# A gated recurrence and feed-forward layer: layer norms moved to ScalarE, and the recurrence reordered on GpSimd and VectorE

**Trace summary.** One profiled execution on the slowest core, in us unless ns is written; L12 is line 12 of the kernel. 1 busy time (PEld: TensorE's weight loads), 2 busy tenths in 40 slices (PEclk: granted clock), 3 DMA queues, 4 the chain that ended last, 5 costly groups with the idle time before them and its releaser, 6 DMA issues. The chain is left out here.

```text
span 1067.0 us, 13783 instructions
## 1 busy us (share of the span) xinstructions
PE 946.0 (89%) x4880; PEld 728.0 (68%) x4880; DVE 641.0 (60%) x1032; ACT 412.6 (39%) x725; POOL 343.2 (32%) x202
## 2 busy tenths in 40 slices
PE   3129999889899999898899999988899999999998
PEld 3127656777788766587688866677688875678886
DVE  7987653698456852678636864478835765232223
ACT  2406454222234555333233654333222555433331
POOL 7540011565440001365542001256544000254441
PEclk9559989899899989999899998999999998999999
DMA  9001213322222210522221220421222221122321
GB/s 280 32 1 40 47 35 112 107 63 85 90 89 72 61 41 2 188 79 70 89 81 49 81 66 18 150 97 60 89 78 78 72 52 41 50 89 94 102 80 42
DMA packets 33548, 81.37 MB, mean 76 GB/s; under 512 B 5648, under 2 KB 5648, under 8 KB 32400
## 3 DMA queue, kind: packets, MB, share of 16 engines
q1 hardware_dynamic: 33472, 80.41, 24.5%
HBM read 63.35 MB, written 4.19 MB: 63 GB/s over the span
## 5 line engine op out<-in xcount | busy, mean ns | idle before, releaser
L373 POOL TENSOR_TENSOR gu_lo<-raw_gu,gu_hi 128x1024 fp32r<-128x1024 f32 x64 | 153.2, 2394 | 589.4 <-ACT gu_hi L487 589.4
L913 PE MATMUL ps<-h_hi,gu_hi 128*128 128x512 f32 x512 | 205.6, 402 | 5.0 <-DVE gsil L867 5.0
L914 PE MATMUL ps<-h_lo,gu_hi 128*128 128x512 f32 x512 | 202.4, 395 | 0.0
L915 PE MATMUL ps<-h_hi,gu_lo 128*128 128x512 f32 x512 | 202.3, 395 | 0.0
L805 DVE TENSOR_REDUCE mx<-ps 128x1 f32<-128x512 f32 (+3 forms) x256 | 112.5, 484 | 74.3 <-PE ps L1006 73.6
L591 ACT ACTIVATE act_hi<-prod 128x512 fp32r<-128x512 f32 x64 | 40.4, 632 | 253.3 <-DVE prod L872 253.3
L867 DVE SCALAR_TENSOR_TENSOR gsil<-th,ps 128x512 f32<-128x512 f32 x64 | 43.3, 677 | 141.0 <-ACT th L587 141.0
L545 ACT ACTIVATE e_row<-ps 128x512 f32<-128x512 f32 (+1 forms) x192 | 90.8, 521 | 92.5 <-PE ps L1026 91.7
L377 POOL TENSOR_TENSOR wd_lo<-raw_d,wd_hi 128x512 fp32r<-128x512 f32 x64 | 94.1, 1470 | 90.4 <-ACT wd_hi L493 90.4
L913 PEld LDWEIGHTS ps<-h_hi,gu_hi 128*128 128x128 f32 x512 | 97.1, 190 | 30.2 <-DVE gsil L867 9.0
L915 PEld LDWEIGHTS ps<-h_hi,gu_lo 128*128 128x128 f32 x512 | 96.6, 189 | 22.7
(11 more groups left out here) (156 smaller groups left out, 1630.5 us busy)
## 6 DMA issues: line engine op xcount, KB each, us to landing
raw_gu<-w_gu_dram SPq DMA_DIRECT2D x64, 512.0 KB, 3.3
raw_d<-w_down_dram SPq DMA_DIRECT2D x64, 256.0 KB, 3.0
x_sb<-x_dram SPq DMA_DIRECT2D x16, 256.0 KB, 3.6
vT<-ctxT_dram SPq DMA_DIRECT2D x4, 1024.0 KB, 8.9
q_st<-q_st SPq DMA_DIRECT2D x16, 256.0 KB, 2.9
k_st<-k_st SPq DMA_DIRECT2D x16, 256.0 KB, 2.9
out_dram<-base SPq DMA_DIRECT2D x16, 256.0 KB, 2.1
q_st<-q_lo SPq DMA_DIRECT2D x32, 64.0 KB, 2.0
```

Of the source, the lines that this page charges most:

```text
L373: pool.tensor_tensor(gu_s[f % 2][1][:], raw_gu[f % 2][:], f32(gu_s[f % 2][0][:]), ALU.subtract).then_inc(gu_lo, 1)
L913: pe.matmul(dst, w_hi, m_hi, start=start, stop=False)
L914: pe.matmul(dst, w_hi, m_lo, start=False, stop=False)
L915: return pe.matmul(dst, w_lo, m_hi, start=False, stop=stop)
```

**Timings so far.**

| | before |
|---|---|
| time, median of 3 runs | 1065.28 us (1063.98 to 1066.85) |
| span of the profiled execution | 1067.0 us |
| TensorE busy | 946.0 us, 89% of the span |
| VectorE busy | 641.0 us, 60% |
| ScalarE busy | 412.6 us, 39% |
| GpSimd busy | 343.2 us, 32% |
| mean granted clock of TensorE | 0.933 |

**Task.**

```python
x = x + jnp.tanh(g_xattn[0]) * _wkv_recurrence(w, u, _layernorm(x), ctx)   # k = normed x, v = ctx
x = x + jnp.tanh(g_ffn[0]) * _ffn(_layernorm(x))
# recurrence, per column and row t:  y = (p + e^(u+k) v) / (q + e^(u+k));  p, q decay by e^w and add e^k v, e^k
# _ffn: causal attention with 16 heads gives mod = 0.1 * tanh(attn @ A);
#       gate = silu(h @ W_in.T + mod * (h @ A) @ B);  out = residual + (gate * (h @ W_up.T)) @ W_down.T
```

**Change tried.** ScalarE applies both layer norms, as `x * rstd + (-mean * rstd)`. VectorE now keeps the negative mean, and GpSimd makes the added term with one more multiply of four columns (`norm_add`, `hn_add`) behind the power operation. The first norm stands at the end of ScalarE's step 1, the second at the end of step 14. GpSimd does the next batch's work first in a step and the two weight subtractions behind it; a product is done one step after its reciprocal. VectorE's recurrence is cut into pieces: the q scan stands between gsil and prod, the p scan and the first weighting behind act_lo; in the following step the second weighting and the first half of the reciprocal stand between gsil and prod, and the other half behind act_lo. A block starts every second step, so the recurrence lasts from step 2 to step 10. Rows are transposed back two in a step, in steps 11 and 12. No DMA is moved.

```diff
-KEYS_AT, SCANS_AT, RECIP_AT = [2, 3, 5, 6], [3, 4, 6, 7], [(3, 4), (5, 5), (6, 7), (8, 8)]
-Y_AT, NORM2_AT = 9, 13
+NORM1_AT, KEYS_AT, SCANS_AT, RECIP_AT = 1, [2, 4, 6, 8], [3, 5, 7, 9], [4, 6, 8, 10]
+ROWS_AT, NORM2_AT = (11, 12), 13
@@ GpSimd
                 pool.tensor_tensor(rstd[:], var_eps[:], minus_half[:], ALU.pow).then_inc(rstd1, 1)
+                pool.wait_ge(rstd1, 2 * n + 1)
+                pool.tensor_tensor(norm_add[:], neg_mean[:], rstd[:], ALU.mult).then_inc(rstd1, 1)
...
                 pool.tensor_tensor(hn_scale[:], var_both[:], minus_half[:], ALU.pow).then_inc(scale2, 1)
+                pool.wait_ge(scale2, 2 * n + 1)
+                pool.tensor_tensor(hn_add[:], neg_meanb[:], hn_scale[:], ALU.mult).then_inc(scale2, 1)
...
                 for f in range(NF):
+                    if not last:
+                        if f == 1:
+                            rstd_of_x(b + 1)
+                        for cb in range(DB):
+                            if f == RECIP_AT[cb] + 1:
+                                product(b + 1, cb)
+                            if f == SCANS_AT[cb]:
+                                weigh_values(b + 1, cb)
+                        if f == NORM2_AT + 1:
+                            scales_of_x1(b + 1)
                     if f + 2 < NF:
                         low_gu(b, f + 2)
                     if f + 1 < NF:
                         low_d(b, f + 1)
@@ ScalarE
+            def norm1_apply(n):
+                act.wait_ge(rstd1, 2 * n + 2)
+                if not isinstance(n, int) or n > 0:
+                    act.wait_ge(hnT_ps, n * DB)
+                for tb in range(TB):
+                    op = act.activation(norm[:, tb, :], x_sb[:, tb, :], ACT.Identity, scale=rstd[:, tb:tb + 1], bias=norm_add[:, tb:tb + 1])
+                op.then_inc(xn_rdy, 1)
...
                     if not last and f in KEYS_AT:
                         kexp_step(b + 1, KEYS_AT.index(f))
+                    if not last and f == NORM1_AT:
+                        norm1_apply(b + 1)
+                    if not last and f == NORM2_AT + 1:
+                        norm2_apply(b + 1)
@@ VectorE
                     dve.scalar_tensor_tensor(gsil[:], ...).then_inc(gsil_rdy, 1)
+                    if not last:
+                        n = b + 1
+                        for cb in range(DB):
+                            if f == SCANS_AT[cb]:
+                                scan_q(n, cb)
+                            if f == RECIP_AT[cb]:
+                                values_in(n, cb)
+                                recips(n, cb, 0)
+                        if f - 1 in ROWS_AT:
+                            residual1(n, 2 * ROWS_AT.index(f - 1) + 1)
...
                     dve.tensor_tensor(act_s[f % 2][1][:], ...).then_inc(act_lo, 1)
                     if not last:
                         if f == 0:
                             norm1(n)
                         for cb in range(DB):
                             if f == SCANS_AT[cb]:
+                                scan_p(n, cb)
+                                weights(n, cb)
+                            if f == RECIP_AT[cb]:
+                                recips(n, cb, 1)
+                            if f == KEYS_AT[cb]:
+                                keys(n, cb, False)
+                        if f - 1 in ROWS_AT:
+                            x1_stats(n, 2 * ROWS_AT.index(f - 1) + 1)
+                        if f in ROWS_AT:
+                            residual1(n, 2 * ROWS_AT.index(f))
+                            x1_stats(n, 2 * ROWS_AT.index(f))
                         if f == NORM2_AT:
                             norm2(n)
@@ TensorE
-                    if not last and Y_AT <= f < Y_AT + TB:
-                        rows_y(b + 1, f - Y_AT)
+                    if not last and f in ROWS_AT:
+                        rows_y(b + 1, 2 * ROWS_AT.index(f))
...
                     if f >= 1:
                         down(f - 1)
+                    if not last and f in ROWS_AT:
+                        rows_y(b + 1, 2 * ROWS_AT.index(f) + 1)
```

More of the change, by code:

```diff
@@ L37 @@
 DGE_SCRATCH = 1024
-DVE_OWN_PER_BATCH = 42
+DVE_OWN_PER_BATCH = 52
 E_AT = [0, 640, 1024, 512]
@@ L134, in flamingo_layer @@
         bn6 = place("bn6", [P, TB, 6], F32)
-        mean = place("mean", [P, TB], F32)
+        neg_mean = place("neg_mean", [P, TB], F32)
+        norm_add = place("norm_add", [P, TB], F32)
+        hn_add = place("hn_add", [P, TB], F32)
         var = place("var", [P, TB], F32)
@@ L140, in flamingo_layer @@
         bn6b = place("bn6b", [P, TB, 6], F32)
-        meanb = place("meanb", [P, TB], F32)
+        neg_meanb = place("neg_meanb", [P, TB], F32)
         varb = place("varb", [P, TB], F32)
@@ L379, in _ @@
             rstd_of_x(0)
-            pool.wait_ge(rstd1, 1)
+            pool.wait_ge(rstd1, 2)
             for i in range(3):
@@ L416, in batch @@
                         low_d(b, f + 1)
[L417 to L426, removed]
             with pool.Fori(0, NB - 1) as b:
@@ L443, in kexp_step, with norm2_apply @@
                 act.activation(k_of(cb, first), k_of(cb, first), ACT.Exp, bias=shift[:, cb:cb + 1]).then_inc(kexp_rdy, 1)
+            def norm1_apply(n):
[5 more added lines that the diff above has]
+                op.then_inc(xn_rdy, 1)
+            def norm2_apply(n):
+                act.wait_ge(scale2, 2 * n + 2)
+                act.wait_ge(xnT_ps, (n + 1) * DB)
+                for tb in range(TB):
+                    op = act.activation(norm[:, tb, :], x_sb[:, tb, :], ACT.Identity, scale=hn_scale[:, tb:tb + 1], bias=hn_add[:, tb:tb + 1])
+                op.then_inc(hn_rdy, 1)
+            norm1_apply(0)
             for cb in range(DB):
@@ L479, in normed @@
                     act.activation(h_s[0][:, db, :], ps[:, HB[db], :], ACT.Copy, scale=ln2_sb[:, db:db + 1]).then_inc(h_hi, 1)
+            norm2_apply(0)
             normed(0)
@@ L637, in norm1 @@
                 mine(op)
-                moments(bn6, mean, var)
+                moments(bn6, neg_mean, var)
                 dve.tensor_scalar(var_eps[:], var[:], LN_EPS, None, ALU.add).then_inc(stats1, 1)
[L641 to L648, removed]
             def keys(n, cb, first, bank=TPB):
@@ L660, in scans, with scan_q @@
             def scans(n, cb, first=False):
+                scan_q(n, cb, first)
+                scan_p(n, cb, first)
+                weights(n, cb, first)
+                values_in(n, cb, first)
+            def scan_q(n, cb, first=False):
                 if cb == 0:
@@ L700, in norm2 @@
                 dve.scalar_tensor_tensor(var_both[:], var_epsb[:], RMS_EPS, varb[:], ALU.mult, ALU.add).then_inc(stats2, 1)
[L701 to L706, removed]
                 dve.wait_ge(rstd2, n + 1)
@@ L875, in batch @@
                     if not last:
-                        n = b + 1
                         if f == 0:
                             norm1(n)
[L879 to L883, removed]
                         for cb in range(DB):
                             if f == SCANS_AT[cb]:
[L886 to L889, removed]
-                            if f == RECIP_AT[cb][0]:
-                                recips(n, cb, 0 if RECIP_AT[cb][1] > f else None)
-                        if f in KEYS_AT and f not in SCANS_AT:
-                            keys(n, KEYS_AT.index(f), False)
-                        if Y_AT <= f < Y_AT + TB:
-                            residual1(n, f - Y_AT)
-                            x1_stats(n, f - Y_AT)
+                                scan_p(n, cb)
[9 more added lines that the diff above has]
+                            x1_stats(n, 2 * ROWS_AT.index(f))
                         if f == NORM2_AT:
```

28 lines of the change are left out of this document (17 added, 11 removed).

**After the run.** Run time went down by 4.1%.

| | before | changed |
|---|---|---|
| time, median | 1065.65 us (4 executions) | 1023.64 us (1016.67 to 1032.84, 4 executions) |
| span of the profiled execution | 1067.0 us | 1014.9 us |
| TensorE busy | 946.0 us | 926.1 us |
| VectorE busy | 641.0 us | 606.9 us |
| ScalarE busy | 412.6 us | 436.6 us |

The time is 0.9587 of before, with a 95% interval of 0.9548 to 0.9625; this ratio leaves out the execution of 1032.84, which counts as slow, and the median of the other three is 1019.92. Two further measurements of the changed kernel gave 1022.66 us against 1065.33 (0.9602, 0.9579 to 0.9625) and 1021.99 against 1066.40 (0.9570, 0.9532 to 0.9609). The forecast was 1028, in a range of 1016 to 1045.

The account below looks back on a forecast made before the run. TensorE, busy 89% of the span, bounds the kernel, with its waits caused by late VectorE. Profiled execution 1067.0 - 33.1 (stretches) - 4.5 (start-up) = 1029.4; its span lies 1.7 above the median, so 1028, range 1016 to 1045.

Parts of the forecast that it names:

- signs of being wrong: L1080's step 10 to 11 or 11 to 12 over 12 us, gsil waits in steps 5 to 10, or normed_T waits.
- the stretches: Gate's modulation matmul from step 1 to 15: 129 to 131 us in the first three batches, gaining 33.1 in all.
- the third rival: GpSimd and VectorE meet less, step 10 isn't late, no low stretch follows: 1018; chance 0.12.
- The pair: VectorE's odd and even steps, 3 to 10: 8.8 plus 9.35, 18.1 us against TensorE's 17.7; turns 3.7 a block.
- The last product: GpSimd, step 10: product ends 13.5 us after L1080, TensorE asks at 11.7; a wait of 1.8 instead of 4.2.
- The second rival: All six remaining TensorE waits are followed by 6.8 us at 1.2 GHz, 20.4 instead of 3.4: 1045; chance 0.10.
- The norm: First norm on ScalarE: 2.93 us for four operations, GpSimd multiply 0.2; TensorE waits 1.6 instead of 2.9.
- The start-up: Before batch 0: first norm 3.3, added waits -0.4, second norm 1.6 of 2.7; gain 4.5 us, bounds 1.9 to 5.6.
- The first: Turns with GpSimd cost more: second scan's own time is 2.25, not 1.16; yT wait grows, 1040; chance 0.14.
- The fourth: The norm belongs on VectorE: moving it costs 1 us each and gains nothing, 1042; chance 0.03.
- The fifth: Slower than before: VectorE's pair waits out GpSimd's work; break-even at a pair of 21, 1081 at 22.5; chance 0.05.
- The sixth: Recurrence's end only moves from step 8 to 10 and TensorE loses as much there: 1065; chance 0.03.

Follow-up runs that it names:

- the run with the cut: Changed kernel with GpSimd's weight subtractions cut to 8 columns and the rest of the low parts set to zero: 1018.07 us (0.9560).

**Why the prediction was right, and where its sizes were off.**

The sign, the main mechanism and the range held: the waits that it named went, for the reason that it gave, and 1023.6 lies 4.4 below the forecast. None of its signs of being wrong came (L1114's step from 10 to 11 took 8.6 us, that from 11 to 12 took 9.8). But the stretches took 127.1 and not 129 to 131: at the end of the recurrence the forecast was wrong, and the third rival was right. That the time came so near is in part luck. With the measured terms the sum gives 1067.0 - 41.3 - 5.7 - 1.7 = 1018.3; the medians lie 2 to 6 us above that, by something that is not in the sum. Step by step:

| term | predicted | measured |
|---|---|---|
| VectorE's pair against TensorE's | 18.1 against 17.7 | at most 17.4 against 17.6 |
| lateness at step 10 | 1.75 | none |
| wait for yT, a batch | 1.8 | 0 |
| wait for the norm, a batch | 1.6 | 1.8 |
| third residual, a batch | 0.4 | 0.3 |
| low clock in the stretches, in all | 3.4 | 0 |
| gain of the stretches | 33.1 | 14.8 + 13.3 + 13.2 = 41.3 |
| gain ahead of the first projection | 4.5 | 81.32 - 75.60 = 5.7 |

**The pair.** This is the term that was mis-sized. The odd step was put at 8.8 and took 676.33 - 667.97 = 8.4, the even one at 9.35 and took 685.53 - 676.52 = 9.0, part of which is already waiting for `th`. The turns were put at 3.7 a block; from the rows they are 0.7 on the q scan, 2.0 on the first weighting and 0.2 on the second, 2.9 (3.1 and 3.3 in the next two pairs). A pair 0.4 longer than TensorE's seems little, but its sign decided: above 17.7 the lateness adds up from step 4 to step 10, below it there is none.

**The last product.** The sum put it 13.5 behind the modulation matmul of step 10, 1.75 of that being lateness, and TensorE's request at 11.7. Without lateness 11.75 is left, and that is what happened:

```profile
738.70 1.30 POOL L368 TENSOR_TENSOR yT<-kv,kexp 128x512 f32<-128x512 f32 x1
```

```profile
740.05 0.66 PE L966 MATMUL ps<-ident,yT 128*128 128x128 f32 x4
```

The product ends at 740.00 and the transposes start at 740.05. The changed kernel has no time left over here, which is why the 1.8 taken away in step 2 turned into a yT wait of 1.2, until the product was moved.

**The clock.** With six waits of 1.6 to 1.8 forecast, three of 1.7 to 1.8 came, and no low stretch followed any of them. The second rival fell.

**The norm.** ScalarE's four operations took 2.92, as taken from the earlier trace rows, and GpSimd's added multiply 0.20, as chosen near its lower end:

```profile
657.84 2.92 ACT L456 ACTIVATE norm<-x_sb,norm_add,rstd 128x512 f32<-128x512 f32 x4
```

```profile
655.50 0.20 POOL L356 TENSOR_TENSOR norm_add<-neg_mean,rstd 128x4 f32<-128x4 f32 x1
```

The wait of 1.8 was called the norm's; the run with the cut showed that 1.3 of it is VectorE's statistics in turn with GpSimd.

**The start-up.** Of the 2.7 that ScalarE gains in the second norm, 1.6 was taken, for fear of base_mul behind b_s. base_mul did wait, 4.40, but without that wait the projection came only 0.3 earlier, counted from the norm: the transposes and ScalarE's hn_hi set the time there. Taking all of the 2.7 gives 5.6, and 5.7 was measured; the two further profiles of the changed kernel have the projection at 76.21 and 76.14, 5.1 and 5.2 earlier than before.

**The rivals.** The first (a second scan of 2.25 by itself) fell: it takes 1.22. The fourth fell with the norms back on VectorE: about 10 us slower. The fifth's mechanism and break-even were shown by GpSimd's work put behind the subtractions. The sixth fell. The third, 1018, was right in mechanism (no lateness, no low clock), and is what the sum gives with the measured terms; the medians lie 2 to 6 us above it.

**What the sum doesn't explain.** Stretches and start-up gained 47.0 us, and the last batch 0.5; medians fell by 42.7 to 45.7 in the three measurements. The profiled execution gained 52.1, the rest of it in attention parts that the change does not touch. So the median execution gives some 2 to 5 us back, by this sum in the attention parts; no profile of such an execution shows it. In the profiled ones the attention part's granted clock differs along with its time; why it differs from one execution to the next is open, and no execution of the changed kernel above 1020.13 us has a profile.

**What to carry to other kernels.**

When an engine that takes turns with another runs late, look first for what its instructions take alone, beside the other engine's list; the difference, not the order of the work, may be the whole cause. Spreading a block over two steps costs nothing as long as its lateness does not grow from round to round: work out the sign of the drift, since it adds up to a wait at the end of the chain. At 0.2 us a pair that wait was 0.2; at 3.2 it was 7.0, and the gain was gone. After a wait is removed, ask which later step had no time left over; here a wait of 1.8 us that was removed came back as one of 1.2 until the last product was moved too.

**What was not expected of the hardware.**

- A four-column operation on VectorE took about as long as a whole GpSimd subtraction beside it: neg_mean 1.34 and base_mul 4.40, 0.16 and 0.17 alone. Such small operations are cheap only where GpSimd is quiet.
- GpSimd pays for the turns as well: gu_lo took 3.04 and wd_lo 1.75 in the pair shown, where they take 2.41 and 1.29 to 1.31 when VectorE holds nothing.
- On GpSimd a multiply of four columns took 0.20 where the power operation on four took 1.01.
